# Value biases folded into the output biases, and an expert bias added by VectorE: a two-layer attention and expert kernel

## The chip, the cores and the metric

The kernel runs on one core of one Trainium2 chip. Its time is the device time of one execution in microseconds (us); the median of three executions before the change is 1474.42 us (1471.33 to 1479.51).

## What is computed

Two layers, each a cross attention (16 heads of 16) and a feed-forward part, on x of 2048 rows of 256 and a context of 1601 rows of 256, all in fp32. Cut to what matters here:

```python
# attention of a layer (layer 1 transposes its weights)
Q, K, V = q @ Wq + bq, k @ Wk + bk, v @ Wv + bv        # v is the context
attn = softmax(Q K^T / sqrt(16) with mask)
out = (attn @ V) @ Wo + bo
# feed-forward part of layer 0: eight experts, one per row, 256 rows each at most
gate, idx = max(softmax(x @ Wr + br)), argmax(...)
h = relu(expert_in @ W1[e] + b1[e])
eo = h @ W2[e] + b2[e]
# whole
x = x + attention0(layernorm(x));  x = x + experts0(layernorm(x))
x = x + attention1(layernorm(x));  x = x + heads1(layernorm(x))
```

A row of attn sums to one, so a bias bv that is the same in every row of V leaves attn @ V as that same bv, and `out` holds bv @ Wo once.

## The kernel before

The program is a row of stages, each a block of five instruction streams (TensorE, VectorE, ScalarE, GpSimd, SyncE) that meet only through semaphores; a stage begins when all streams of the one before have ended.

`prepare` makes queries, keys and values. It takes four blocks of rows: three with 512 rows of x and 512 of the context, and a last one with 512 of x and 65 of the context. In each block TensorE does, in this order: turn the context (L455, out a_pC), turn the normalised x (L455, out a_pX), the keys of layer 0 (`project(K0)`, L462, out a_pK), the values of layer 0 (`values(0)`), the keys of layer 1, the queries of layer 0 (L462, out a_pX), the values of layer 1 (`values(1)`). `values` walks over the tiles of 128 context rows: two products of 128x256 (L470), and a third from the single row `brow` and a row of ones (L472) that adds bv. An fp32 product of the program stands as two matmul records in the trace, so a tile has four records of L470 and two of L472. ScalarE empties each result (L344, L356, L375, L377) and also turns the mask into bf16 (L363). VectorE cuts each key or query block into three bf16 parts (`cut`, L399 to L404), K0, K1 and then Q, and after that does the statistics of the next block of x (L169, L174); GpSimd takes the root, and VectorE normalises (L178), which the next turn of x waits for. After the last block TensorE counts the mask (L501) and VectorE reads a flag from the counts, by which the first attention takes its way.

`router` closes the first attention and picks experts. SyncE issues in this order: the routing weights and bias (L706, L707), the sums of the attention (L590), the output bias as a copy in all partitions (`t.bo`, L591), Wo (L593). VectorE takes the reciprocal of the sums (L616), SyncE writes it out and loads it back spread (L596, L612) with the numerators and x. VectorE multiplies (L622), TensorE does the product with Wo into `t.pa` (L654), GpSimd adds `t.bo` to x (L638), VectorE adds the product (L629).

`experts` runs eight experts with every buffer double. SyncE loads the rows xs and W1 of expert e once the hidden product of expert e-2 is done, and W2, b1 and b2 of e once its second product (e-2) is done. TensorE's round: the hidden product of e (L925), the turn of the rows of e+1 (`turn`, L917), which waits for the loads of e+1, then the second product of e: for both halves two products (L935) and one from the single row b2 and a row of ones (L936). ScalarE applies relu and b1 between (L891), VectorE copies the turned rows (L900) and the result (L907), GpSimd stores it.

`Closing` closes the second attention while it runs. SyncE loads its copy of the layer-1 output bias `t.bo` in `weights` at u == 1, and GpSimd adds it to x.

Of the kernel before, what the change touches and what calls it, by code (L numbers as in the profile page):

```python
# [14 lines left out]
FP32 = mybir.dt.float32  # L15
# [192 lines left out]
def prepare(nc, m, d, mask, fast):  # L208


    with ExitStack() as ctx:
# [10 lines left out]
        brow = sb("brow", [1, 2, D], FP32)  # L222
# [45 lines left out]
        def _(sp):  # L268
# [30 lines left out]
            for l in range(2):  # L299
                sp.dma_start(brow[0:1, l, :], d[f"L{l}_xattn_bv"].rearrange("(a n) -> a n", a=1)).then_inc(w_in, 16)  # L300
# [38 lines left out]
        def _(act):  # L339
# [30 lines left out]
            act.wait_ge(w_in, 16 * 8)  # L370
# [65 lines left out]
        def _(pe):  # L436
# [11 lines left out]
            pe.wait_ge(w_in, 16 * 8)  # L448
# [17 lines left out]
            def values(l, tiles, rows):  # L466
                for j in range(tiles):
                    to = pC[0:rows, j // 2, (j % 2) * D:(j % 2 + 1) * D]
                    for c in range(DC):
                        nc.tensor.matmul(to, cT[:, c, j * P:j * P + rows], w[f"wv{l}"][:, c, :],  # L470
                                         start=c == 0, stop=False)
                    last = nc.tensor.matmul(to, m.ones[0:1, 0:rows], brow[0:1, l, :], start=False, stop=True)  # L472
                last.then_inc(v_done, 1)
# [196 lines left out]
def router(nc, m, d, causal):  # L670


    with ExitStack() as ctx:
# [9 lines left out]
        br = sb("br", [1, E1], FP32)  # L683
        rank = sb("rank", [P, NT, E1], FP32)
# [7 lines left out]
        consts, own, zeroed = sem("consts"), sem("own"), sem("zeroed")  # L692
        logits, l_ready, lowered, expd = sem("logits"), sem("l_ready"), sem("lowered"), sem("expd")
# [10 lines left out]
        @block.sync  # L704
        def _(sp):
            sp.dma_start(wr[:], d["L0_ffn_Wr"].rearrange("(k p) n -> p k n", p=P)).then_inc(t.w_in, 16)  # L706
            sp.dma_start(br[:], d["L0_ffn_br"].rearrange("(a n) -> a n", a=1)).then_inc(t.w_in, 16)  # L707
            t.weights(sp)
            for p in range(NB // 2):
                t.load(sp, p)  # L710
            sp.wait_ge(consts, CONSTS)
            sp.dma_start(d["slots_in"].rearrange("(p n) d -> p n d", p=P),
                         zero[:].unsqueeze(1).to_broadcast([P, T // P, D])).then_inc(zeroed, 16)
            sp.wait_ge(zeroed, 16)
            ones_beside_shift(sp, m, causal, m.k, m.k_ones)
            sp.wait_ge(m.k_ones, 16 * 2 * len(m.k))

        @block.gpsimd
        def _(pool):
            pool.wait_ge(t.b_in, 16)  # L720
            for p in range(NB // 2):
                t.gpsimd(pool, p)
            pool.wait_ge(zeroed, 16)
            for j in range(NT):
                pool.wait_ge(slotted, j + 1)
                nc.gpsimd.indirect_dma_start(
                    out=d["slots_in"], out_offset=bass.IndirectOffsetOnAxis(ap=m.slots[:, j:j + 1], axis=0),
                    in_=rows[:, j, :], in_offset=None, bounds_check=T - 1, oob_is_err=False,
                ).then_inc(scattered, 16)
            pool.wait_ge(scattered, 16 * NT)  # L730
# [13 lines left out]
        def _(dve):  # L744
# [7 lines left out]
            t.invert(dve)  # L752
            V.memset(zero[:], 0.0).then_inc(consts, 1)
# [38 lines left out]
        def _(pe):  # L792
            pe.wait_ge(t.w_in, 16 * 3)
            for p in range(NB // 2):
# [20 lines left out]
def experts(nc, m, d):  # L815

    with ExitStack() as ctx:
# [7 lines left out]
        w1, w2, b1, b2, xs, xsT, hT, eo, pT, ph, pe_ = [], [], [], [], [], [], [], [], [], [], []  # L825
        for b in range(2):
# [3 lines left out]
            b2.append(sb(f"b2{b}", [1, D], FP32))  # L830
# [12 lines left out]
        eo_free = sem("eo_free")  # L843
# [14 lines left out]
        def _(sp):  # L858
# [3 lines left out]
            def body(p, b, e):  # L862
# [9 lines left out]
                sp.dma_start(b2[b][:], d["L0_ffn_b2"][bass.ds(e, 1), :]).then_inc(second_in[b], 16)  # L872
# [12 lines left out]
        @block.scalar  # L885
        def _(act):
            def body(p, b, e):
                act.wait_ge(hidden, e + 3)
                act.wait_ge(second_in[b], (p + 1) * (16 * 3))
                for k in range(DC):  # L890
                    ins = nc.scalar.activation(hT[b][:, k, :], ph[b][:, k * CAP:(k + 1) * CAP], ACT.Relu,  # L891
                                               bias=b1[b][:, k:k + 1])
                ins.then_inc(hT_ready, 1)
            both(act, body)

        @block.vector
        def _(dve):
# [4 lines left out]
            def body(p, b, e):  # L902
# [4 lines left out]
                nc.vector.tensor_copy(eo[b][:].rearrange("p k c -> p (k c)"), pe_[b][:]).then_inc(copied, 1)  # L907
# [4 lines left out]
        def _(pe):  # L912
# [8 lines left out]
            def body(p, b, e):  # L921
# [9 lines left out]
                pe.wait_ge(second_in[b], (p + 1) * (16 * 3))  # L931
                for j in range(SC):
                    to = pe_[b][:, j * D:(j + 1) * D]
                    for c in range(DC):
                        nc.tensor.matmul(to, hT[b][:, c, j * P:(j + 1) * P], w2[b][:, c, :], start=c == 0, stop=False)  # L935
                    last = nc.tensor.matmul(to, m.ones[0:1, :], b2[b][:], start=False, stop=True)  # L936
# [153 lines left out]
class Closing:  # L1090
# [8 lines left out]
    WEIGHTS = 3 + HC  # L1099
# [30 lines left out]
    def weights(t, sp, u):  # L1130
# [4 lines left out]
        elif u == 1:  # L1135
            with nc.allow_non_contiguous_dma(reason="a bias as a column"):
                sp.dma_start(t.bm[:], d["L1_ffn_bm"].rearrange("(k p) -> p k", p=P)).then_inc(t.w_in, 16)
            sp.dma_start(t.bo[:], d["L1_xattn_bo"].rearrange("(a n) -> a n", a=1).to_broadcast([P, D])
                         ).then_inc(t.w_in, 16)
# [1075 lines left out]
def program(nc, d, out):  # L2215
# [10 lines left out]
    with ExitStack() as ctx:  # L2226
# [12 lines left out]
        router(nc, m, d, causal)  # L2239
# [29 lines left out]
```

## Time and profile before

| | |
|---|---|
| three executions | median 1474.42 us, 1471.33 to 1479.51 |
| the profiled execution | 1474.41 us, of it a span of 1472.9 us |
| TensorE | 1170.2 us busy, 79% of the span, 6868 records |
| VectorE | 832.2 us, 56% |
| ScalarE | 800.5 us, 54% |
| GpSimd | 276.5 us, 19% |

The profile gives, by stage: `prepare` from 0 to about 140 us, the first attention to about 354, the router to about 484, the experts to about 546, the gathering of their results to about 629, then the second attention and the last experts to the end. Busy time of an engine is a share over all of these; what sets the end of one stage is read from the timeline of that stage, where each row has the start, the time, the engine, the line, the operation (out<-in), the count, and in brackets how long the engine had been idle and for whom.

### The profile page before, as it was taken

What the parts mean: (1) busy time and instruction counts of PE and PEld (TensorE: products, weight loads), DVE (VectorE), ACT (ScalarE), POOL (GpSimd) and SP (SyncE); (2) the same over time, 40 slices, a digit from 0 to 9 for tenths busy, and PEclk for the clock granted to TensorE, in tenths of its full rate; (3) what the DMA queues carried; (4) which work ended last, traced back from release to release, by engine and by line L of the source; (5) the groups of instructions that cost most, each with busy time, mean ns of one, the idle gap of its engine ahead of it and who ended that gap; (6) DMA issues with size and microseconds to landing.
All of it is one profiled execution on the core that took longest, in us unless ns stands there. A gap on an engine that the chain in (4) does not pass through costs nothing. (4 is left out here: it accounts for less than half of the span.)

```text
span 1472.9 us, 19209 instructions
## 1 busy us (share of the span) xinstructions
PE 1170.2 (79%) x6868; PEld 416.8 (28%) x6870; DVE 832.2 (56%) x1222; ACT 800.5 (54%) x1294; POOL 276.5 (19%) x320
## 2 busy tenths in 40 slices
PE   6986888884372662378889889999897889998897
PEld 4443122221372441122233222222221112222222
DVE  2544777770422123555767888778811665656655
ACT  3342477774000001124456566667586887778786
POOL 3000000000304114022123333215143010204100
PEclk9987799998665796657799999999998999999999
DMA  5673121211600431424252223223204935522550
GB/s 195 212 219 86 40 72 49 75 44 52 206 15 18 137 111 26 170 71 98 67 107 69 61 54 93 55 55 64 44 19 107 219 64 134 110 68 62 129 122 15
DMA packets 102616, 133.09 MB, mean 90 GB/s; under 512 B 25785, under 2 KB 84320, under 8 KB 98424
## 3 DMA queue, kind: packets, MB, share of 16 engines
q1 hardware_dynamic: 96696, 119.56, 31.7%
q0 software_dynamic: 5824, 12.30, 3.2%
q8 instruction: 55, 0.90, 0.3%
q14 instruction: 41, 0.34, 0.1%
HBM read 93.72 MB, written 40.51 MB: 91 GB/s over the span
## 5 line engine op out<-in xcount | busy, mean ns | idle before, releaser
L1754 ACT ACTIVATE t_prob<-t_s 128x512 f32<-128x512 f32 (+4 forms) x848 | 419.3, 564 | 202.3 <-PE t_s L1877 199.5
L1802 DVE TENSOR_REDUCE t_part_max<-t_m 128x2 f32<-128x1024 f32 (+3 forms) x448 | 440.2, 1030 | 139.3 <-PE t_m L1935 90.5
L2101 ACT ACTIVATE x_hm<-x_pu,x_b 128x1024 f32<-128x1024 f32 x256 | 271.3, 1111 | 58.6 <-PE x_pu L2154 58.6
L1895 PE MATMUL t_o<-t_prob,t_vo 128*32 128x512 f32 (+4 forms) x1696 | 215.9, 582 | 8.4 <-ACT t_prob L1754 5.1
L1877 PE MATMUL t_s<-q,k 98*128 98x512 bf16 (+8 forms) x592 | 171.6, 375 | 4.4 <-ACT t_prob L1754 4.1
L2154 PE MATMUL x_pu<-x_h,x_w 32*128 32x512 f32 x1024 | 150.6, 658 | 29.8 <-ACT x_hm L2101 26.6
L2126 DVE SCALAR_TENSOR_TENSOR x_we<-x_pe,x_b,x_wb 128x512 f32<-128x512 f32 x120 | 89.9, 749 | 113.5 <-PE x_pe L2165 113.2
L2165 PE MATMUL x_pe<-x_hm,x_w 128*32 128x512 f32 x1024 | 138.4, 613 | 7.0 <-DVE x_we L2126 5.7
L1935 PE MATMUL t_m<-k,q 48*128 48x512 bf16 (+4 forms) x640 | 112.0, 369 | 38.9 <-PEq L101 18.0
L2132 DVE TENSOR_TENSOR x_acc<-x_acc,x_we 128x512 f32<-128x512 f32 x120 | 94.3, 786 | 4.1
L1877 PE MATMUL t_s<-q,fast_k 99*128 99x512 bf16 (+3 forms) x256 | 79.6, 397 | 3.4 <-ACT t_prob L1754 3.2
L2154 PEld LDWEIGHTS x_pu<-x_h,x_w 32*128 32x128 f32 x1024 | 41.0, 187 | 130.4 <-ACT x_hm L2101 119.5
L1935 PEld LDWEIGHTS t_m<-k,q 48*128 48x128 bf16 x640 | 29.4, 94 | 169.7 <-DVE t_part_max L1802 100.2
L1877 PEld LDWEIGHTS t_s<-q,k 98*128 98x128 bf16 (+2 forms) x592 | 47.5, 101 | 99.5 <-ACT t_prob L1754 63.3
L1935 PE MATMUL t_m<-fast_k,q 49*128 49x449 bf16 x256 | 44.7, 385 | 25.6 <-DVE t_part_max L1802 11.6
L1741 POOL TENSOR_SCALAR_AFFINE_SELECT t_prob<-t_prob 128x512 f32<-128x512 f32 (+1 forms) x52 | 33.1, 638 | 128.5 <-ACT t_prob L1754 128.5
L1895 PEld LDWEIGHTS t_o<-t_prob,t_vo 128*32 128x32 f32 (+1 forms) x1696 | 34.1, 109 | 74.8 <-issue 50.7
L891 ACT ACTIVATE f_hT<-f_ph,f_b 128x256 f32<-128x256 f32 x16 | 6.7, 471 | 86.0 <-PE f_ph L925 86.0
L2165 PEld LDWEIGHTS x_pe<-x_hm,x_w 128*32 128x32 f32 x1024 | 20.4, 108 | 107.3 <-ACT x_hm L2101 84.5
L666 PE MATMUL g_pa<-ident,g_xn 128*128 128x128 f32 x32 | 7.3, 420 | 48.7 <-DVE g_xn L537 48.7
L1715 POOL COPY t_vo<-v 128x768 f32<-128x768 f32 (+1 forms) x20 | 14.6, 729 | 157.1 <-PE t_o L1895 156.9
L1762 ACT COPY t_neg_rows<-t_s 32x128 bf16<-32x128 bf16 x32 | 8.1, 253 | 64.6 <-PE t_s L1905 64.4
(227 smaller groups left out, 1150.6 us busy)
## 6 DMA issues: line engine op xcount, KB each, us to landing
x_wb<-w_t SPq DMA_DIRECT2D x128, 256.0 KB, 11.8
sums<-t_osb SPq DMA_DIRECT2D x32, 256.0 KB, 2.3
q<-q_first SPq DMA_DIRECT2D x64, 96.0 KB, 2.3
q<-q_other SPq DMA_DIRECT2D x64, 96.0 KB, 2.3
k_other<-a_parts SPq DMA_DIRECT2D x12, 384.0 KB
f_w<-in_L_ffn_W SPq DMA_DIRECT2D x16, 256.0 KB, 3.4
a_mraw<-in_mask_Bx1xSxS_bk POOLq DMA_DIRECT2D x4, 800.5 KB, 6.6
k_first<-a_parts SPq DMA_DIRECT2D x12, 256.0 KB
```

The source lines that it names most:

```text
L1715: nc.gpsimd.tensor_copy(vo[l % 2][:, lo:hi, :, 0:DH], m.v[layer][:, lo:hi, at].rearrange("p k (h r) -> p k h r", r=DH)).then_inc(s.v_in, 1)
L1741: nc.gpsimd.affine_select(out=late, in_=late, compare_op=ALU.is_ge, fill=0.0, base=0, pattern=[[0, HU], [1, P]], channel_multiplier=-1).th ...
L1754: nc.scalar.activation(prob[w % path.pbufs][0:rows, h, c:], scores[r % RING][0:rows, c:], ACT.Exp, scale=DH ** -0.5).then_inc(s.ring_free, 1)
L1802: nc.vector.tensor_reduce(part_max[:, :, pair, t, part], mx[g % 2][:, :, 0:end - c], AXIS.X, ALU.max).then_inc(s.taken, 1)
L1877: last = nc.tensor.matmul(ps, k[path.turn[u] % path.kslots][whole, h, at:at + rows], q[u % QSLOTS][whole, h, c:], start=True, stop=not pat ...
L1895: last = nc.tensor.matmul(out[32 * head:32 * head + 32, c:], vo[path.turn[u] % 2][0:rows, kt, head, :], prob[w % path.pbufs][0:rows, h, c: ...
L1935: last = nc.tensor.matmul(mx[g % 2][:, par, 0:end - c], q[u % QSLOTS][rows, 2 * par + pair, t * P:(t + 1) * P], k[path.turn[u] % path.kslo ...
L2101: nc.scalar.activation(hm[n % HB][:], pu[n % RING][:], ACT.Gelu, bias=hw.b1[:, e:e + 1]).then_inc(active, 1)
L2126: V.scalar_tensor_tensor(out=weighed_[e % 2][:] if e else to[:], in0=pe_[:], scalar=hw.b2[:, e:e + 1], in1=wb[c][:, e, :], op0=ALU.add, op ...
L2132: V.tensor_tensor(to[:], to[:], weighed_[e % 2][:], ALU.add).then_inc(summed, 1)
L2154: last = nc.tensor.matmul(to, hw.w1[a * HD:(a + 1) * HD, e, :], hw.h[a * HD:(a + 1) * HD, i, c, :], start=True, stop=True)
L2165: last = nc.tensor.matmul(pe_[a * HD:(a + 1) * HD, :], hw.w2[:, e, :], hm[(2 * g + a // 2) % HB][:, a % 2 * TB:(a % 2 + 1) * TB], start=Tr ...
```

## The change

The single row `brow` and its products in `values` are gone. In the router SyncE also loads both bv as columns and the output bias of layer 1 (into the `t.bo` of `Closing`, which no longer loads it); VectorE spreads the columns to 128 wide, TensorE does four products with Wo of each layer into the second `t.pa`, and VectorE adds the results to the two output biases. GpSimd and TensorE wait for that (`bo_ready`). In the experts, all eight b2 are loaded at once as a copy in all partitions, and VectorE adds b2 while it takes the result out of PSUM.

```diff
@@ prepare
-        brow = sb("brow", [1, 2, D], FP32)
-            for l in range(2):
-                sp.dma_start(brow[0:1, l, :], d[f"L{l}_xattn_bv"].rearrange("(a n) -> a n", a=1)).then_inc(w_in, 16)
                     for c in range(DC):
-                        nc.tensor.matmul(to, cT[:, c, j * P:j * P + rows], w[f"wv{l}"][:, c, :],
-                                         start=c == 0, stop=False)
-                    last = nc.tensor.matmul(to, m.ones[0:1, 0:rows], brow[0:1, l, :], start=False, stop=True)
+                        last = nc.tensor.matmul(to, cT[:, c, j * P:j * P + rows], w[f"wv{l}"][:, c, :],
+                                                start=c == 0, stop=c == DC - 1)
@@ router, SyncE, behind wr and br
+            with nc.allow_non_contiguous_dma(reason="biases as columns"):
+                for l in range(2):
+                    sp.dma_start(bv[:, l, :], d[f"L{l}_xattn_bv"].rearrange("(k p) -> p k", p=P)).then_inc(bv_in, 16)
+            sp.dma_start(bo1[:], d["L1_xattn_bo"].rearrange("(a n) -> a n", a=1).to_broadcast([P, D])).then_inc(bo1_in, 16)
             t.weights(sp)
@@ router, GpSimd
-            pool.wait_ge(t.b_in, 16)
+            pool.wait_ge(bo_ready, 2)
@@ router, VectorE
             t.invert(dve)
+            dve.wait_ge(bv_in, 32)
+            V.tensor_copy(bv_wide[:], bv[:].unsqueeze(3).to_broadcast([P, 2, DC, P])).then_inc(bv_ready, 1)
+            dve.wait_ge(bv_made, 1)
+            dve.wait_ge(t.b_in, 16)
+            dve.wait_ge(bo1_in, 16)
+            for layer, bo in enumerate((t.bo, bo1)):
+                V.tensor_tensor(bo[:], bo[:], t.pa[1][:, 0, layer * D:(layer + 1) * D], ALU.add).then_inc(bo_ready, 1)
             V.memset(zero[:], 0.0).then_inc(consts, 1)
@@ router, TensorE
             pe.wait_ge(t.w_in, 16 * 3)
+            pe.wait_ge(bv_ready, 1)
+            for l, wo in enumerate((t.wo, m.wo1)):
+                for c in range(DC):
+                    last = nc.tensor.matmul(t.pa[1][:, 0, l * D:(l + 1) * D], bv_wide[:, l, c, :], wo[:, c, :],
+                                            start=c == 0, stop=c == DC - 1)
+            last.then_inc(bv_made, 1)
+            pe.wait_ge(bo_ready, 2)
@@ experts
+        b2 = sb("b2", [P, E1, D], FP32)
-                sp.dma_start(b2[b][:], d["L0_ffn_b2"][bass.ds(e, 1), :]).then_inc(second_in[b], 16)
+            sp.dma_start(b2[:].rearrange("p e n -> p (e n)"), d["L0_ffn_b2"].rearrange("(o e) n -> o (e n)", o=1)
+                         .to_broadcast([P, E1 * D])).then_inc(b2_in, 16)
             both(sp, body)
-                nc.vector.tensor_copy(eo[b][:].rearrange("p k c -> p (k c)"), pe_[b][:]).then_inc(copied, 1)
+                nc.vector.tensor_tensor(eo[b][:], pe_[b][:].rearrange("p (k c) -> p k c", k=SC),
+                                        b2[:, bass.ds(e, 1), :].to_broadcast([P, SC, D]), ALU.add).then_inc(copied, 1)
+            dve.wait_ge(b2_in, 16)
             take(0, 0)
-                        nc.tensor.matmul(to, hT[b][:, c, j * P:(j + 1) * P], w2[b][:, c, :], start=c == 0, stop=False)
-                    last = nc.tensor.matmul(to, m.ones[0:1, :], b2[b][:], start=False, stop=True)
+                        last = nc.tensor.matmul(to, hT[b][:, c, j * P:(j + 1) * P], w2[b][:, c, :],
+                                                start=c == 0, stop=c == DC - 1)
@@ Closing.weights, u == 1
-            sp.dma_start(t.bo[:], d["L1_xattn_bo"].rearrange("(a n) -> a n", a=1).to_broadcast([P, D])
-                         ).then_inc(t.w_in, 16)
```

Where the order of instructions moves, it stands here as a listing of the program gives it (line, operation, out<-in, shape). TensorE in a block of `prepare`, before:

```order
L462 MATMUL a_pK<-a_cT,a_wk 128x512 x4
L470 MATMUL a_pC<-a_wv,a_cT 128x256 x2
L472 MATMUL a_pC<-a_brow,ones 128x256
L470 MATMUL a_pC<-a_wv,a_cT 128x256 x2
L472 MATMUL a_pC<-a_brow,ones 128x256
L470 MATMUL a_pC<-a_wv,a_cT 128x256 x2
L472 MATMUL a_pC<-a_brow,ones 128x256
L470 MATMUL a_pC<-a_wv,a_cT 128x256 x2
L472 MATMUL a_pC<-a_brow,ones 128x256
L462 MATMUL a_pK<-a_cT,a_wk 128x512 x4
```

and the same place now:

```order
L459 MATMUL a_pK<-a_cT,a_wk 128x512 x4
L467 MATMUL a_pC<-a_wv,a_cT 128x256 x8
L459 MATMUL a_pK<-a_cT,a_wk 128x512 x4
L459 MATMUL a_pX<-a_xT,a_wq 128x512 x4
```

The four single-row products between the keys of the two layers are gone; the rest keeps its order.

SyncE's queue at the start of the router, before (e_ and r_ are tiles of the router, w_bo is the output bias that `Closing` uses):

```order
L706 DMA r_wr<-in_L_ffn_Wr 128x2x8
L707 DMA r_br<-in_L_ffn_br 1x8
L590 DMA e_sums<-sums 128x1x256
L591 DMA e_bo<-in_L_xattn_bo 128x256
L593 DMA e_wo<-in_L_xattn_Wo 128x2x256
```

and now:

```order
L706 DMA r_wr<-in_L_ffn_Wr 128x2x8
L707 DMA r_br<-in_L_ffn_br 1x8
L710 DMA r_bv<-in_L_xattn_bv 128x2x1 x2
L711 DMA w_bo<-in_L_xattn_bo 128x256
L586 DMA e_sums<-sums 128x1x256
L587 DMA e_bo<-in_L_xattn_bo 128x256
L589 DMA e_wo<-in_L_xattn_Wo 128x2x256
```

The two loads of columns and the load of w_bo are new, and they stand ahead of the load of the sums.

SyncE's queue at the start of the experts now (f_b of 128x2048 is all of b2, f_b of 128x2x1 is b1):

```order
L890 DMA f_b<-in_L_ffn_b 128x2048
L869 UNCONDITIONAL_BRANCH
L869 ISA
L882 ISA
L882 DMA f_xs<-slots_in 128x2x256
L884 DMA f_w<-in_L_ffn_W 128x2x256
L886 DMA f_w<-in_L_ffn_W 128x2x256
```

The copy of all b2 stands ahead of the rows and W1 of the first expert; before, the queue began with those.

## Rows read from the trace of the kernel before

**Rows 1.** Timeline of TensorE, second block of `prepare`: start us, us, engine, line, operation.
```profile
53.19 1.03 PE L470 MATMUL a_pC<-a_wv,a_cT 128*128 128x256 f32 x4
...
54.77 1.13 PE L470 MATMUL a_pC<-a_wv,a_cT 128*128 128x256 f32 x4
55.83 0.69 PE L472 MATMUL a_pC<-a_brow,ones 1*128 1x256 f32 x2
56.45 1.13 PE L470 MATMUL a_pC<-a_wv,a_cT 128*128 128x256 f32 x4
...
59.82 3.70 PE L462 MATMUL a_pK<-a_cT,a_wk 128*128 128x512 f32 x8
```

**Rows 2.** Timeline, end of the same block: VectorE, and TensorE's next turn of x.
```profile
64.86 0.69 DVE L399 CAST a_parts<-a_kf 128x1024 bf16<-128x1024 f32 x1 [6.03 <-ACT a_kf L344]
...
72.80 1.40 DVE L169 BATCH_NORM_STATS2 a_stats<-a_xb 128x6 f32<-128x256 f32 x4
...
76.40 1.50 DVE L178 TENSOR_SCALAR a_xn<-a_xb,a_mv,a_rstd 128x256 f32<-128x256 f32 x4 [1.68 <-POOL a_rstd L188]
...
77.95 1.97 PE L455 MATMUL a_pX<-ident,a_xn 128*128 128x128 f32 x8 [1.25 <-DVE a_xn L178]
```

**Rows 3.** Timeline of TensorE, last block of `prepare`.
```profile
113.55 1.11 PE L472 MATMUL a_pC<-a_brow,ones 1*65 1x256 f32 x2
...
114.59 1.97 PE L462 MATMUL a_pK<-a_cT,a_wk 128*128 128x65 f32 x8
...
121.87 0.64 PE L472 MATMUL a_pC<-a_brow,ones 1*65 1x256 f32 x2
...
122.67 10.96 PE L501 MATMUL a_pK<-mask,a_ones_bf 128*128 128x512 bf16 x62 [0.16 <-issue]
```

**Rows 4.** Windows: us, busy by engine, TensorE's clock, DMA share, GB/s.
```profile
73.50:77.95 4.45, 1.97 (x8) 1.57 (x8) 2.58 (x11) 4.34 (x5) 2.07 (x3) 0.57 1.10 298
...
504.24:536.03 31.79, 28.99 (x121) 19.39 (x121) 6.92 (x10) 4.20 (x10) 3.61 (x5) 1.00 0.53 149
```

**Rows 5.** Timeline: bias columns in `prepare`, then the router; SPq is SyncE's queue.
```profile
7.79 0.98 SPq L303 DMA_DIRECT2D a_bcol<-in_L_xattn_bk  x2
...
359.20 0.61 SPq L590 DMA_DIRECT2D e_sums<-sums  x1
359.86 0.60 SPq L591 DMA_DIRECT2D e_bo<-in_L_xattn_bo  x1
...
362.28 1.75 DVE L616 RECIPROCAL e_sums<-e_sums 128x256 f32<-128x256 f32 x1 [29.70 <-DMA e_sums<-sums]
...
377.13 1.22 DVE L622 TENSOR_TENSOR e_num<-e_num,e_inv 128x1024 f32<-128x1024 f32 x1 [12.36 <-DMA e_inv<-inverses]
...
385.08 1.21 DVE L629 TENSOR_TENSOR x<-x,e_pa 128x1024 f32<-128x1024 f32 x1
```

**Rows 6.** Timeline, one round of the experts.
```profile
504.24 1.99 PE L925 MATMUL f_ph<-f_xsT,f_w 128*128 128x256 f32 x8
504.35 0.69 DVE L907 COPY f_eo<-f_pe 128x512 f32<-128x512 f32 x1 [3.24 <-PE f_pe L936]
...
506.07 0.60 PE L917 MATMUL f_pT<-ident,f_xs 128*128 128x128 f32 x4
...
507.33 1.12 PE L935 MATMUL f_pe<-f_w,f_hT 128*128 128x256 f32 x4 [0.66 <-ACT f_hT L891]
...
510.70 1.99 PE L925 MATMUL f_ph<-f_xsT,f_w 128*128 128x256 f32 x8
```

**Rows 7.** Timeline: the first turn of the experts, and one load of W1.
```profile
487.81 1.11 PE L917 MATMUL f_pT<-ident,f_xs 128*128 128x128 f32 x4 [32.05 <-DMA f_w<-in_L_ffn_W]
...
506.97 0.44 SPq L866 DMA_DIRECT2D f_w<-in_L_ffn_W  x1
```

**Rows 8.** The tile f_w (W1 and W2): its loads, from issue to landing.
```profile
DMA to landing us min/median/max: 3.0/3.4/4.2
```

**Rows 9.** DMA from 1232 to 1272 us: x_wb, 8 KB runs copied to 32 partitions each.
```profile
DMA packets 1539, 8.43 MB, mean 211 GB/s; under 512 B 512, under 2 KB 512, under 8 KB 512
```

More of the change, by code:

```diff
@@ L369, in _ @@
                 nc.scalar.copy(dst[:], pK[i % 2][:, :, 0:D]).then_inc(wT_sb, 1)
-            act.wait_ge(w_in, 16 * 8)
+            act.wait_ge(w_in, 16 * 6)
             def body(i, tiles, rows):
@@ L447, in _ @@
             pe.wait_ge(wT_sb, 4)
-            pe.wait_ge(w_in, 16 * 8)
+            pe.wait_ge(w_in, 16 * 6)
             pe.sem_inc(v_copied, 1)
@@ L667, in turn_block, with router @@
     return last
-def router(nc, m, d, causal):
+def router(nc, m, d, causal, bo1):
     with ExitStack() as ctx:
@@ L683, in router @@
         br = sb("br", [1, E1], FP32)
+        bv = sb("bv", [P, 2, DC], FP32)
+        bv_wide = sb("bv_wide", [P, 2, DC, P], FP32)
         rank = sb("rank", [P, NT, E1], FP32)
@@ L692, in router @@
         consts, own, zeroed = sem("consts"), sem("own"), sem("zeroed")
+        bv_in, bo1_in, bv_ready, bv_made, bo_ready = (
+            sem("bv_in"), sem("bo1_in"), sem("bv_ready"), sem("bv_made"), sem("bo_ready"))
         logits, l_ready, lowered, expd = sem("logits"), sem("l_ready"), sem("lowered"), sem("expd")
@@ L824, in experts @@
         SC = CAP // P
-        w1, w2, b1, b2, xs, xsT, hT, eo, pT, ph, pe_ = [], [], [], [], [], [], [], [], [], [], []
+        w1, w2, b1, xs, xsT, hT, eo, pT, ph, pe_ = [], [], [], [], [], [], [], [], [], []
+        b2 = sb("b2", [P, E1, D], FP32)
         for b in range(2):
@@ L829, in experts @@
             b1.append(sb(f"b1{b}", [P, DC], FP32))
-            b2.append(sb(f"b2{b}", [1, D], FP32))
             xs.append(sb(f"xs{b}", [P, SC, D], FP32))
@@ L842, in experts @@
             sem("turned"), sem("xsT_ready"), sem("hidden"), sem("hT_ready"), sem("made"), sem("copied"))
-        eo_free = sem("eo_free")
+        eo_free, b2_in = sem("eo_free"), sem("b2_in")
         block = ctx.enter_context(nc.Block())
@@ L888, in body @@
                 act.wait_ge(hidden, e + 3)
-                act.wait_ge(second_in[b], (p + 1) * (16 * 3))
+                act.wait_ge(second_in[b], (p + 1) * (16 * 2))
                 for k in range(DC):
@@ L930, in body @@
                 pe.wait_ge(hT_ready, e + 1)
-                pe.wait_ge(second_in[b], (p + 1) * (16 * 3))
+                pe.wait_ge(second_in[b], (p + 1) * (16 * 2))
                 for j in range(SC):
@@ L1098 @@
     CONSTS = 1 + E2
-    WEIGHTS = 3 + HC
+    WEIGHTS = 2 + HC
     TOP, DEN, BEST = range(3)
@@ L2238, in program @@
         m.clear_semaphores(nc)
-        router(nc, m, d, causal)
+        router(nc, m, d, causal, tail.bo)
         experts(nc, m, d)
```

## Prediction

> **What bounds the kernel now.** I read the timeline of the three stages that the diff touches, since a busy share over the whole span says nothing of them; the rest of the program keeps its instructions and should only move.
>
> In `prepare` the reader should see two chains. TensorE works almost without a break from one product to the next: a tile of values takes 56.45 - 54.77 = 1.68 us, and of it the single-row product of bv has 56.45 - 55.83 = 0.62 us, four tiles take 59.82 - 53.19 = 6.63 us [rows 1]. But the block does not end with TensorE. VectorE begins to cut K1 at 64.86, when ScalarE has emptied it, and from there cuts K1 and Q without a pause to 72.80; statistics, root and normalisation take it to 77.95, when TensorE turns x of the next block [rows 2]. So what stands on the path is: turn of x, K0, `values(0)`, K1, and then 77.95 - 64.86 = 13.09 us of VectorE and GpSimd. Queries and `values(1)` lie beside those 13 us.
>
> In the router the path is the load of the sums, the reciprocal at 362.28, its way out and back, and the first multiplication at 377.13 [rows 5]: loads, with TensorE and VectorE idle before them (VectorE 12.36 us).
>
> In the experts TensorE sets the round: hidden product at 504.24, turn at 506.07, second product at 507.33, next round at 510.70, 6.46 us [rows 6], with a full clock and 28.99 of 31.79 us busy [rows 4].
>
> **`prepare`.** Removed: two single-row records in each of 24 full tiles and two tiles of 65 rows. For the price of values without them I take the hidden product of the experts, eight records of the same 128x256 with nothing between: 506.07 - 504.24 = 1.83 us, 0.229 each [rows 6]. Sixteen records are then 3.66 us in place of 6.63, a saving of 2.97 us per call. `values(0)` counts in three blocks: 3 x 2.97 = 8.9 us. `values(1)` counts nothing in these: with K1 and Q at 3.70 us each [rows 1] it would end near 67.9, and the turn of x would come at 75. Is VectorE late then? K1 reaches it 2.97 us earlier, when it has long been idle (6.03 us, [rows 2]), and the cuts behind it keep their length; so the turn of x, too, is 2.97 us earlier.
>
> In the last block both calls are on TensorE's path to the mask counts: 114.59 - 113.55 = 1.04 and 122.67 - 121.87 = 0.80 us [rows 3], together 1.8 us.
>
> What can be given back is clock. Between the end of the values and the turn of x TensorE has 4.45 us with 1.97 us of work, and its clock in that stretch is 0.57 of full, so it has fallen to the lower level, 1.2 GHz [rows 4]. After the change this gap is longer by some 3 us. Bounds: nothing, since it falls already, to K0, values and K1 all at half speed (a rival, below). I take 1.0 us in all, near the lower end, since the fall and the recovery are there before as well. `prepare`: -8.9 - 1.8 + 1.0 = -9.7 us.
>
> The two issues for brow go from SyncE's queue at the start; nothing waits for them last, so nothing.
>
> **Router.** Added ahead of the sums are three issues. Two loads of columns take 0.98 us, by the same kind of load in `prepare`; a bias copied to all partitions takes the distance of the sums' issue from the next, 359.86 - 359.20 = 0.66 us [rows 5]. The sums are issued 1.6 us later, and nothing hides that: the reciprocal waits for them. Their data also stands behind 128 KB of w_bo and the columns' pieces. Bounds: 1.6 us, and 1.6 plus the whole 3.1 us from the sums' issue to the reciprocal once more (362.28 - 359.20), 4.7. I take 1.9, near the lower end, because data of that size is short beside its fixed latency.
>
> The folding itself: a spread of 128x512 on VectorE like the copy of that size (0.69 us), eight records on TensorE (1.83 us, twice that at half clock), two additions of 128x256, a quarter of 1.21 us each [rows 5, 6]. Some 5 us behind the reciprocal, which ends near 366; GpSimd, TensorE and VectorE are wanted at 377.13 + 1.9 = 379. Cover of about 8 us, so nothing; what is queued behind VectorE's wait (fills for tables) is wanted later still. If the cover is gone, each us over counts. In `Closing` the load is one issue less, and early: nothing.
>
> **Experts.** Removed per expert: two single-row products. The second product goes from 510.70 - 507.33 = 3.37 us to the eight plain records' 1.83 [rows 6]: -1.54, eight times, -12.3 us. The addition on VectorE in place of the copy: half of 1.21 us for 128x1024 out of PSUM [rows 5] against 0.69 us; nothing, and VectorE is idle most of the round.
>
> Added: 1 MB of b2 ahead of the first loads. The first turn waits for those [rows 7]. The nearest row is x_wb, also 8 KB runs copied from DRAM into many partitions: 211 GB/s [rows 9]. 1,048,576 bytes at that rate are 5.0 us. Bounds: 3.5 us at the 298 GB/s of the window in [rows 4], and 6 with an issue of 0.6 and a slow start. I take 5.0, since that row has the same kind of transfer.
>
> The Trainium skill, "DMA: Bandwidth & Descriptors", section "Bandwidth", lists 6.15 us for a load of 1 MB and asks for loads of at least that size. By it the term would be 6.2 and the sum 1.2 us higher; no run here has shown such a load yet.
>
> Then the round is 1.83 + 1.26 + 1.83 = 4.9 us, and the loads of W1 become the next thing that is late. Issued at 506.97, 0.90 us behind the hidden product's end, W1 is needed one round after that end [rows 6, 7]; with a landing of 3.0, median 3.4, at most 4.2 us [rows 8] it is there after 3.9, 4.3, 5.1 us. Mostly in time, now and then late by 0.2 us. Bounds: nothing, and rival B. I add 0.4 us for all rounds. Experts: -12.3 + 5.0 + 0.4 = -6.9 us.
>
> **Sum.** -9.7 + 1.9 - 6.9 = -14.7 us on 1474.41 us of the profiled execution, which is the median of the runs to 0.01 us. **1460 us**, 1.0% faster.
>
> **Rivals.**
>
> A. All values count: VectorE is not what ends a block. Then `values(1)` saves another 8.9 us, 1451 us. Against it: VectorE's unbroken run from 64.86 to 72.80. Chance 0.07.
>
> B. Loads set the experts' round. The loads of expert e+2 start 0.9 us behind the hidden product of e, and its own hidden product comes 4.9 us behind its turn, so two rounds cannot be shorter than 4.9 + 0.9 + landing. With a landing of 5.4 us by contention that is 11.2, a round of 5.6 us and not 4.9: 6 rounds, 4 us back, 1464 us. For it: as many bytes in three quarters of the time. Against it: 4.2 was the longest landing. Chance 0.16.
>
> C. In `prepare` the clock falls in the longer gap and stays low until K1 is through, in blocks two and three: K0 (3.7), values (3.7) and K1 (3.7) cost double, 11 us a block at most, 22 in all: 1481 us, no change within 0.5%. For it: 0.57 in the gap. Against it: before, the values of the second block run at full clock, as four records in 55.83 - 54.77 = 1.06 us show beside the experts' 1.83 for eight, so the clock was back by then. Chance 0.05. A router that loses 7 us to the new loads would end in the same band, at 1467 or so, 0.04.
>
> D. Slower: the clock in the experts' loop. If TensorE, with less work and late loads, falls to 1.2 GHz there, hidden product, turn and second product cost 1.83 + 0.60 + 1.83 = 4.3 us more a round, 9.2 in place of 6.46: 7 rounds make it 19 us slower than before, with b2's 5.0 us 24, and in all 1474.4 - 9.7 + 1.9 + 24 = 1491 us. It decides from the point at which the clock is low for more than half of the rounds. Against it: 1.00 in the loop [rows 4], and after the change still 4.3 us of work in 4.9. Chance 0.04.
>
> The Trainium skill, "TensorE: Matmul & The Clock Gate", section "What's actually happening", states that "the default state is throttled, and activity releases the throttle." That rule speaks against taking work from TensorE where another engine sets the pace, as in C and D; the trace agrees in the gap of [rows 4].
>
> **How the numbers follow.** Forecast 0.64, A 0.07, B 0.16, C and the slow router 0.09, D 0.04. A measurement of this kernel tells about 0.5% from no change, 7.4 us. Below 1467 lie A, B and nearly all of the forecast: faster 0.85. Same 0.11 (C, and the forecast's upper edge), slower 0.04. The range takes in the forecast's bounds (b2 at 3 to 6, router at 1.6 to 4.7, values by 0.2 us a call), A's edge and B: 1450 to 1468; what is left out is C, D and half of A.
>
> **What would show it.** In the profile after: values of a full block in about 3.6 us, the turn of x some 3 us sooner after that of the block before, and still behind VectorE's normalisation; the reciprocal about 2 us later behind the router's start; the first turn of the experts about 5 us later behind its stage's start, rounds of 4.8 to 5.0 us with a clock of 1.00. A block that ends with TensorE, a round that waits for W1, or a clock of 0.50 through K0 to K1 would make the terms wrong, as A, B and C say; a round of 9 us would be D.

## The result, and the profile after

| | before | after |
|---|---|---|
| four executions each | median 1476.97 us (1471.33 to 1482.39) | median 1447.88 us (1447.17 to 1448.98) |
| ratio, with its 95% interval | 1 | 0.9835 (0.9804 to 0.9867) |
| span of the profiled execution | 1472.9 us | 1445.7 us |

The ratio is a gain of 24 us on the median that the prediction started from, 0.9835 x 1474.42 = 1450.1 us; the two medians alone differ by 29.1 us, the two profiled spans by 27.2. Forecast were 14.7 us. By the interval of the ratio the gain is 19.6 to 28.9 us: the sign is certain, and the forecast's size is not in it.

Where the time went, by stage. A stage runs from its first instruction to that of the next (the first attention starts with the clearing of its tile t_vo, the router and the experts with their first loads). "Before again" and "after again" are second profiled executions of the same two kernels, from the experiments below.

| us | before | before again | after | after again |
|---|---|---|---|---|
| `prepare` | 140.3 | 137.7 | 129.0 | 126.2 |
| `router` | 125.9 | 123.2 | 126.9 | 127.1 |
| `experts` | 63.0 | 63.1 | 53.7 | 53.7 |
| both attentions, gathering, last experts (not touched) | 1143.7 | 1139.8 | 1136.2 | 1136.2 |

The first pair alone gives -11.3, +1.0, -9.4 and -7.5 us; the second pair -11.5, +3.9, -9.4 and -3.6. `prepare` and the experts come out alike in both pairs, the router and the code that is not touched do not. So a difference of 3 us in one stage of one pair is not yet a finding, and for these two the experiments are needed.

**`prepare`.** TensorE in the second block after the change; each row has start us, us, engine, line, operation, and in brackets how long the engine had been idle and for whom:

```profile
44.43 1.97 PE L452 MATMUL a_pX<-ident,a_xn 128*128 128x128 f32 x8 [5.23 <-DVE a_xn L178]
46.19 5.65 PE L459 MATMUL a_pK<-a_cT,a_wk 128*128 128x512 f32 x8
51.68 3.62 PE L467 MATMUL a_pC<-a_wv,a_cT 128*128 128x256 f32 x16
55.13 3.60 PE L459 MATMUL a_pK<-a_cT,a_wk 128*128 128x512 f32 x8
...
73.16 1.97 PE L452 MATMUL a_pX<-ident,a_xn 128*128 128x128 f32 x8 [5.21 <-DVE a_xn L178]
74.92 4.94 PE L459 MATMUL a_pK<-a_cT,a_wk 128*128 128x512 f32 x8
```

The values take 55.13 - 51.68 = 3.45 us, and [rows 1] had 6.63 for them. VectorE from the end of that block, the same timeline:

```profile
60.07 0.69 DVE L396 CAST a_parts<-a_kf 128x1024 bf16<-128x1024 f32 x1 [2.74 <-ACT a_kf L341]
...
68.01 1.40 DVE L169 BATCH_NORM_STATS2 a_stats<-a_xb 128x6 f32<-128x256 f32 x4
...
71.60 1.50 DVE L178 TENSOR_SCALAR a_xn<-a_xb,a_mv,a_rstd 128x256 f32<-128x256 f32 x4 [1.67 <-POOL a_rstd L188]
```

From the first cut to the next turn of x it is 73.16 - 60.07 = 13.09 us, to the hundredth what [rows 2] gave before (77.95 - 64.86). So `values(1)`, which lies beside it, gave nothing, and the saving of `values(0)` came through whole to VectorE. But the block itself went from 30.45 to 73.16 - 44.43 = 28.73 us, 1.7 us shorter and not 3.2. The rest is in the block's head. The same two rows of before:

```profile
47.50 1.97 PE L455 MATMUL a_pX<-ident,a_xn 128*128 128x128 f32 x8 [2.14 <-DVE a_xn L178]
49.26 4.09 PE L462 MATMUL a_pK<-a_cT,a_wk 128*128 128x512 f32 x8
```

From the turn of x to the values it was 53.19 - 47.50 = 5.69 us, and it is 51.68 - 44.43 = 7.25: in this pair 1.6 us were given back, because K0, the same eight products, took 5.65 us and not 4.09. TensorE had been idle for 5.23 us ahead of the turn, where it had been for 2.14; that the longer gap is the reason does not follow yet, and e1 speaks against it. The windows of after show the clock there (us, busy by engine, TensorE's clock, DMA share, GB/s; the first is the gap, the second lies in the experts' loop):

```profile
69.00:73.16 4.16, 0.00 (x0) 0.00 (x1) 2.29 (x10) 1.57 (x2) 2.07 (x3) 0.72 1.09 322
488.52:520.00 31.48, 27.64 (x132) 22.55 (x131) 8.98 (x13) 5.88 (x14) 5.10 (x7) 1.00 0.64 191
```

The clock falls in the gap, as in [rows 4], and the turn and K0 start at the lower level, 1.2 GHz: the turn takes 1.97 us here, and 1.09 where the clock is full (e7). The last block, which answers to [rows 3]:

```profile
104.34 1.32 PE L467 MATMUL a_pC<-a_wv,a_cT 128*65 128x256 f32 x4
105.50 1.00 PE L459 MATMUL a_pK<-a_cT,a_wk 128*128 128x65 f32 x8
106.34 3.65 PE L459 MATMUL a_pX<-a_xT,a_wq 128*128 128x512 f32 x8
109.83 1.03 PE L467 MATMUL a_pC<-a_wv,a_cT 128*65 128x256 f32 x4
110.69 11.17 PE L497 MATMUL a_pK<-mask,a_ones_bf 128*128 128x512 bf16 x64
```

**Router.** SyncE's queue (SPq), the reciprocal, the folding and the first multiplication, as [rows 5]:

```profile
346.60 0.89 SPq L710 DMA_DIRECT2D r_bv<-in_L_xattn_bv  x2
347.54 0.47 SPq L711 DMA_DIRECT2D w_bo<-in_L_xattn_bo  x1
348.05 0.60 SPq L586 DMA_DIRECT2D e_sums<-sums  x1
...
351.83 1.75 DVE L612 RECIPROCAL e_sums<-e_sums 128x256 f32<-128x256 f32 x1 [30.91 <-DMA e_sums<-sums]
353.50 0.36 DVE L758 COPY r_bv_wide<-r_bv 128x512 f32<-128x512 f32 x1
...
354.00 2.05 PE L808 MATMUL e_pa<-e_wo,r_bv_wide 128*128 128x256 f32 x4 [14.26 <-DVE r_bv_wide L758]
...
358.08 0.41 DVE L763 TENSOR_TENSOR w_bo<-w_bo,e_pa 128x256 f32<-128x256 f32 x1
...
366.99 1.23 DVE L618 TENSOR_TENSOR e_num<-e_num,e_inv 128x1024 f32<-128x1024 f32 x1 [7.76 <-DMA e_inv<-inverses]
```

The new loads hold the sums back by 348.05 - 346.60 = 1.45 us. From the router's first load to the reciprocal it is 6.05 us (3.90 before). The folding runs from 353.50 to 358.49, and it is wanted at 366.99: 8.5 us of cover, nothing on the path.

**Experts.** The first loads and the first turn, and one round, as [rows 6, 7]:

```profile
472.65 0.35 SPq L890 DMA_DIRECT2D f_b<-in_L_ffn_b  x1
...
473.94 0.42 SPq L884 DMA_DIRECT2D f_w<-in_L_ffn_W  x1
...
479.43 1.12 PE L938 MATMUL f_pT<-ident,f_xs 128*128 128x128 f32 x4 [34.83 <-DMA f_w<-in_L_ffn_W]
...
493.17 1.89 PE L946 MATMUL f_ph<-f_xsT,f_w 128*128 128x256 f32 x8
...
495.09 0.42 PEld L938 LDWEIGHTS f_pT<-ident,f_xs 128*128 128x128 f32 x4 [0.43 <-DMA f_w<-in_L_ffn_W]
495.09 0.66 PE L938 MATMUL f_pT<-ident,f_xs 128*128 128x128 f32 x4
...
496.08 1.99 PE L956 MATMUL f_pe<-f_w,f_hT 128*128 128x256 f32 x8 [0.33 <-ACT f_hT L910]
...
497.91 1.89 PE L946 MATMUL f_ph<-f_xsT,f_w 128*128 128x256 f32 x8
498.30 0.69 DVE L926 TENSOR_TENSOR f_eo<-f_pe,f_b 128x512 f32<-128x512 f32 x1 [1.83 <-PE f_pe L956]
```

This round is 497.91 - 493.17 = 4.74 us, with a full clock; of the six, four are 4.65 us and one 4.73. VectorE's addition takes the 0.69 us of the copy in its place. PEld is TensorE's load of weights, and its row shows that this turn waited for a load of W1. The transfer of b2 and the tile f_w (W1 and W2), of the DMA view from 472 to 482 us and of the tile's own view:

```profile
f_b<-in_L_ffn_b SPq DMA_DIRECT2D x1, 1024.0 KB, 5.0
```

```profile
DMA to landing us min/median/max: 2.6/3.1/5.5
```

The long ones are the first four loads, behind b2, with 5.1 to 5.5 us; from 484 us on the landings are 2.6 to 3.9 us, no longer than in [rows 8]. One of the turns there waits for one, that of the round shown: it comes 1.92 us behind the start of its hidden product, where the rounds beside it have 1.73 and 1.72. The first turn stands 479.43 - 472.65 = 6.78 us behind the stage's first load, where it stood 487.81 - 484.28 = 3.53 before ([rows 7], and the first two loads of before):

```profile
484.28 0.40 SPq L864 DMA_DIRECT2D f_xs<-slots_in  x1
484.78 0.41 SPq L866 DMA_DIRECT2D f_w<-in_L_ffn_W  x1
```

### The profile page after: what moved, and what is told of

Same layout as the page of the kernel before. It is cut to its first block and busy times, and to the rows that moved or that the text cites. A ratio compares the mean times of both kernels' runs of the same rounds, so it can differ in the third digit from the quotient of the medians.

```text
span 1445.7 us, 19058 instructions
## 1 busy us (share of the span) xinstructions
PE 1131.6 (78%) x6794; PEld 406.3 (28%) x6794; DVE 833.1 (58%) x1225; ACT 800.0 (55%) x1294; POOL 276.1 (19%) x320
## 5 line engine op out<-in xcount | busy, mean ns | idle before, releaser
L641 ACT COPY e_xT<-e_pa 128x1024 f32<-128x1024 f32 x4 | 4.0, 1012 | 72.1 <-PE e_pa L662 72.1
```

## The experiments

They ran on three chips, each with executions of before beside them: e1 to e4 (before 1471.37 us, 1464.80 to 1481.59), e5 to e8 (before 1467.18, 1466.20 to 1471.60), e9 to e12 (before 1468.32, 1464.69 to 1480.48). A ratio is to these.

**e1: before again.** No edit: the kernel before once more, for the spread.

> The kernel before, once more and unchanged. In the changed kernel the stages that the diff does not touch (first attention, gathering, second attention, last experts) were together 7.5 us shorter than in the one profile of before (218.1 + 83.6 + 494.5 + 347.6 us there). Theory one, it is the spread of before from one execution to the next, with no cause in the change: a second profile of before has those stages shorter or longer by several us too, and its clock shares move with them. Theory two, the change brings it: the second profile has them within 1 us of the first.

1470.59 us, 0.9984 (0.9960 to 1.0007). The stages stand in the table above. Two things change how the first pair is read. The code that the change doesn't touch took 3.9 us less in this execution of the same kernel. And K0 of the second and third blocks:

```profile
46.00 1.97 PE L455 MATMUL a_pX<-ident,a_xn 128*128 128x128 f32 x8 [2.14 <-DVE a_xn L178]
47.76 5.49 PE L462 MATMUL a_pK<-a_cT,a_wk 128*128 128x512 f32 x8
...
77.85 1.09 PE L455 MATMUL a_pX<-ident,a_xn 128*128 128x128 f32 x8 [2.12 <-DVE a_xn L178]
78.78 5.29 PE L462 MATMUL a_pK<-a_cT,a_wk 128*128 128x512 f32 x8
...
108.48 1.97 PE L455 MATMUL a_pX<-ident,a_xn 128*128 128x128 f32 x8 [2.62 <-DVE a_xn L178]
```

K0 took 5.49 and 5.29 us here against 4.09 and 4.22 in the first execution, with the same instructions. The kernel before also pays for the clock, once more and once less. In e3 and e5 below, which keep the short gap of before, K0 takes 5.34 and 5.24, and 5.46 and 5.23 us: the first execution of before is the odd one. In the third block here the clock is even full up to the end of the gap, the turn takes 1.09 us, and the clock falls 1 us behind the gap's end, while TensorE works (windows of the gap, and from K0 on; columns as above):

```profile
75.74:77.85 2.11, 0.00 (x0) 0.00 (x0) 1.50 (x4) 2.11 (x3) 1.33 (x2) 1.00 1.09 381
...
78.78:84.07 5.29, 5.29 (x11) 2.27 (x10) 0.00 (x0) 1.01 (x1) 0.00 (x0) 0.68 0.90 279
```

Blocks of 29.59, 31.85 and 30.63 us are what the next ones are compared with.

**e2 and e3: one half of the change each.** e2 has the new `prepare` and router with the old experts; e3 the old ones with the new experts.

```diff
@@ e2: the change, with
+def experts(...):     # as before
@@ e3: the kernel before, with
+def experts(...):     # as in the change
```

> The values' biases folded as in the change, the experts as before. If the parts are independent: prepare 129 us in place of 140 (11 less), router 1 us longer, experts 63 us as before, in all about 10 us faster than before. If the gain of the experts depended on the router's part (b2 and the clock left by the folding), the sum of this run's gain and that of the run with the experts alone would miss the whole change's by several us.

> The experts' part alone, the rest as before. By my sum, mended by the profile after: the first turn 3.2 us later behind the stage's start, rounds of 4.65 us in place of 6.4, stage about 53.7 us in place of 63.0, in all 9 to 10 us faster. By the rival that the loads of W1 set the round: rounds of 5.3 us or more and W1's landing as what ends the wait before the turn; stage above 57 us.

e2: 1461.97 us, 0.9930 (0.9897 to 0.9963); `prepare` 127.1, router 127.8, experts 63.0 us. e3: 1458.10 us, 0.9904 (0.9876 to 0.9932); `prepare` 137.2, router 125.4, experts 53.8 us. The halves multiply to 0.9930 x 0.9904 = 0.9835, the whole change's ratio, so neither hides the other. The experts' stage is 9.3 us shorter in e3 than in e1, and the ratio says 14.1 us (10.0 to 18.2): the stage lies just below what the times say, and what makes up the rest is not shown.

**e4 and e5: the values of one layer only.** e4 keeps the row and its products for layer 0, so only `values(1)` is short; e5 keeps them for layer 1, so only `values(0)` is. Both have the new experts; the router folds the one layer that is without its row.

```diff
@@ values, e4 (e5: l == 1, l != 1)
-                                                start=c == 0, stop=c == DC - 1)
+                                                start=c == 0, stop=c == DC - 1 and l != 0)
+                    if l == 0:
+                        last = nc.tensor.matmul(to, m.ones[0:1, 0:rows], brow[:], start=False, stop=True)
```

> As the change, but values(0) keeps its single-row products, with the bias of layer 0 not folded: only values(1) is shorter. Theory one, the cuts of K1 and Q on VectorE end each block: three blocks keep 30.2 to 30.4 us from turn to turn, and only the last block is shorter, by 0.8 us or a little more; prepare 139 us. Rival A, all of the values count on TensorE: 3 us less from turn to turn, prepare near 131 us.

> As the change, but values(1) keeps its single-row products, with the bias of layer 1 not folded: only values(0) is shorter. Theory one, VectorE ends each block: the turns of x are as far apart as in the whole change (26.8, 28.7, 27.8 us) or nearer, since TensorE idles less before them and its clock falls for less time; prepare 129 to 131 us. Rival A: half of the gain, turns 29 us apart, prepare near 135 us.

e4: 1461.29 us, 0.9930 (0.9900 to 0.9960). e5: 1453.94 us, 0.9900 (0.9875 to 0.9924). The turns of x in e4, TensorE's timeline:

```profile
47.92 1.97 PE L454 MATMUL a_pX<-ident,a_xn 128*128 128x128 f32 x8 [5.23 <-DVE a_xn L178]
79.79 1.97 PE L454 MATMUL a_pX<-ident,a_xn 128*128 128x128 f32 x8 [5.21 <-DVE a_xn L178]
110.89 1.97 PE L454 MATMUL a_pX<-ident,a_xn 128*128 128x128 f32 x8 [5.71 <-DVE a_xn L178]
```

and in e5:

```profile
42.78 1.97 PE L454 MATMUL a_pX<-ident,a_xn 128*128 128x128 f32 x8 [2.15 <-DVE a_xn L178]
71.32 1.20 PE L454 MATMUL a_pX<-ident,a_xn 128*128 128x128 f32 x8 [2.12 <-DVE a_xn L178]
98.66 1.97 PE L454 MATMUL a_pX<-ident,a_xn 128*128 128x128 f32 x8 [2.62 <-DVE a_xn L178]
```

In e4 the blocks are 79.79 - 47.92 = 31.87 and 31.10 us, with 29.64 for the first: e1's to half a microsecond. TensorE finishes sooner and is idle the longer, 5.2 us in place of 2.1, for the same normalisation by VectorE. In e5 they are 28.54 and 27.34, with 26.31 for the first, which is all of the change's gain, and the idle time is as before. Rival A, by which all values count, is out: it needed some 3 us a block in e4. `prepare` is 139.3 us in e4 and 127.0 in e5, where 139 and 129 to 131 were expected.

**e6: the loads out of the way.** The columns and the output bias of layer 1 are loaded behind the sums, the bias and Wo, ahead of SyncE's wait for the reciprocal. The 1 MB of b2 is loaded in the router, behind the clearing of the slots, into a tile that outlives it.

```diff
@@ router, SyncE
-            (the loads of bv and bo1)
-            t.weights(sp)
+            t.weights(sp, late)
@@ weights, behind the load of Wo
+        late()            # the loads of bv and bo1
         sp.sem_inc(t.x_free, 2)
         sp.wait_ge(t.inverted, 1)
@@ router, SyncE, ahead of the wait for the cleared slots
+            sp.dma_start(m.b2[:].rearrange("p e n -> p (e n)"), ...).then_inc(m.b2_in, 16)
```

> As the change, but the columns of bv and the copy of the layer-1 output bias are loaded behind the sums, the output bias and Wo in the router, and all of b2 is loaded in the router's queue behind the zero fill, not at the start of the experts. If the order of the queue is what the router and the experts' start lost: reciprocal 3.9 us behind the router's start in place of 6.05, first turn of the experts 3.5 us behind the stage's start in place of 6.8, in all 5 us faster than the change. Rival, the loads are late wherever they stand (the folding itself or the data is the price): within 1 us of the change.

1439.32 us, 0.9797 (0.9772 to 0.9823). From the router's first load to the reciprocal it is 3.60 us (6.05 in after). The folding is not late for that: it ends at 353.93, and the first multiplication starts at 360.93. The first turn of the experts stands 3.52 us behind the stage's first load, and it is the same two rows as before the change:

```profile
467.65 0.42 SPq L887 DMA_DIRECT2D f_xs<-slots_in  x1
...
471.17 1.11 PE L941 MATMUL f_pT<-ident,f_xs 128*128 128x128 f32 x4 [32.02 <-DMA f_w<-in_L_ffn_W]
```

The experts take 49.9 us in place of 53.7. So b2's term was real, and was made by its place in the queue: the four executions with moved loads (e6, e8, e10, e12) have 49.9 to 50.1 us. The router's term shows in the reciprocal, 3.4 to 3.8 us behind the first load in these four and 5.6 to 6.1 in the seven with the loads ahead of the sums. In the whole stage it is less clear: 125.0, 128.0, 124.4 and 122.8 us in the four.

**e7: the gap filled.** Behind `values(1)`, in the three full blocks, six products of the identity with raw weights, whose result nothing reads, once ScalarE has emptied the queries.

```diff
                 values(1, tiles, rows)
+                if tiles > 1:
+                    pe.wait_ge(q_read, i + 2)
+                    for n in range(6):
+                        nc.tensor.matmul(pX[:, 0, :], m.ident[:], wraw[:, 0, 0:2, :]..., start=True, stop=True)
```

> As the change, with six products more per block on TensorE, behind values(1), whose results nothing reads. Theory, the clock: the gap of some 7 us before each turn of x lets TensorE fall to 1.2 GHz, and the turn and K0 behind it lose about 2 to 3 us a block by it: with the gap filled K0 takes 3.6 us in place of 5.65 and 4.94, turns 25.5 us apart, prepare 3 to 6 us shorter. Rival, the low clock there is hidden or comes all the same: prepare 129 us within 1 us.

1443.26 us, 0.9838 (0.9807 to 0.9869). The clock does not fall in the gap any more, and what stands behind it runs at the higher level, TensorE's timeline:

```profile
69.54 1.09 PE L452 MATMUL a_pX<-ident,a_xn 128*128 128x128 f32 x8 [1.52 <-DVE a_xn L178]
70.47 3.60 PE L459 MATMUL a_pK<-a_cT,a_wk 128*128 128x512 f32 x8
```

The turn takes 1.09 us and not 1.97, K0 3.60 and not 4.94 to 5.65. The second and third blocks are 25.85 and 25.64 us (28.73 and 27.82 in after), and `prepare` is 122.5. The first block, 26.35, gains nothing: its K0 had a full clock already (3.70 us in after). The time as a whole is no better than the change's 0.9835 on another chip, so the stage shows the gain and the time alone does not.

**e8: both.** e6 and e7 together.

> The moved loads and the filled gap together. If both theories hold and the parts are independent: 5 us and 3 to 6 us, together 8 to 11 us faster than the change, about 1438 us; with neither, the change's 1448 us.

1436.45 us, 0.9778 (0.9751 to 0.9805). `prepare` 119.9, experts 50.1 us. e6 and e8 differ by 2.9 us with intervals that overlap, so whether the filling is worth its place on top of e6 was asked once more.

**e9 to e12: the change, e6, e7 and e8 beside each other on one chip.** No new edits.

> The change itself on one chip with the three versions, for differences among them and a second look at the stages that the diff does not touch. Theory one, their 7.5 us of the first pair of profiles is spread: first attention, gathering, second attention and last experts together within the 1139 to 1145 us that two profiles of before, and those of the other kernels, show. Theory two, the change shortens them: again some 1136 us or less, and below every look of before. Time against before: 0.983 to 0.987, where my terms mended by the profiles (prepare -11, router +2, experts -9.5, nothing else) give 18 to 19 us of 1470.

> The moved loads beside the change on the same chip. By the profiles so far (experts 3.8 us shorter than in the change, first multiplication of the router 2.9 us sooner): 5 to 7 us faster than the change. Rival, the time gained in the router is lost again in waits behind it: 4 us or less.

> The filled gap beside the change on the same chip. By the turns of x (26.4, 25.9, 25.6 us apart in place of 26.8, 28.7, 27.8): 5 us faster than the change. Rival, the gain in prepare is given back behind it, as its one look with a router of 128.5 us may say: 2 us or less.

> Both beside the change on the same chip. If the two add up: 10 to 12 us faster than the change; if one gives back what the other gains, no better than the moved loads alone.

| | median (lowest to highest) us | ratio (95%) | `prepare` | router | experts | not touched |
|---|---|---|---|---|---|---|
| e9, change | 1448.38 (1444.73 to 1451.40) | 0.9852 (0.9816 to 0.9888) | 126.2 | 127.1 | 53.7 | 1136.2 |
| e10, loads moved | 1439.91 (1436.29 to 1451.50) | 0.9806 (0.9763 to 0.9849) | 127.3 | 124.4 | 49.9 | 1135.9 |
| e11, gap filled | 1443.95 (1436.80 to 1452.26) | 0.9815 (0.9772 to 0.9858) | 121.4 | 127.5 | 53.6 | 1146.4 |
| e12, both | 1434.94 (1430.79 to 1445.33) | 0.9770 (0.9727 to 0.9813) | 121.9 | 122.8 | 50.1 | 1138.6 |

By the medians, moving the loads gives 8.5 us, filling 4.4 and both 13.4, where 5 to 7, 5 and 10 to 12 were expected. The intervals of neighbours overlap, so the order of the four rests on the stages, where the terms come back: experts 3.8 and 3.7 us shorter in e10 and e12, `prepare` 4.9 and 4.3 us shorter in e11 and e12. The windows of e9 and of e11 show the same gap and what is behind it, without and with filling (columns as above):

```profile
67.00:71.06 4.06, 0.00 (x1) 0.01 (x1) 2.19 (x9) 1.46 (x2) 2.07 (x3) 0.67 1.10 340
71.06:78.50 7.44, 7.44 (x21) 4.66 (x22) 0.00 (x0) 1.86 (x3) 0.00 (x0) 0.72 0.85 252
```

```profile
66.00:70.05 4.05, 2.53 (x12) 1.32 (x11) 2.18 (x9) 1.55 (x2) 2.07 (x3) 1.00 1.09 330
70.05:75.00 4.95, 4.95 (x19) 2.98 (x20) 0.00 (x0) 1.40 (x2) 0.00 (x0) 1.00 1.03 327
```

The column "not touched" holds the same code in all four, and reaches from 1135.9 to 1146.4 us. e8 and e12 are the fastest kernel of this study, 2.2 to 2.3% faster than before.

## Why the prediction was right, and where it was not

The sign, and what sets the end of each stage, were right; b2's term had its mechanism wrong, and the size of the whole was too small. The gain was forecast at 14.7 us, and the ratio gives 24, with 19.6 as the lower end of its interval. The median after, 1447.88, lies 2 us below the range's lower end; by the ratio it is 1450.1, inside by 0.1 us, and that is luck. Step by step:

- **"`values(0)` counts in three blocks"** at 2.97 us each: right in kind, shown by e4 and e5, and a little small. With e1 and e9, whose K0 took much the same (3.70, 5.49, 5.29 and 3.70, 5.35, 4.80 us), the blocks are 3.28, 3.42 and 2.96 us shorter (29.59, 31.85, 30.63 to 26.31, 28.43, 27.67), 9.7 in place of 8.9; the values alone are 3.18 us shorter in each. The price was read from eight records that end in another kind of product, 1.83 us or 0.229 each; sixteen in a row take 3.45 us, 0.216 each.
- **"`values(1)` counts nothing in these"**: right. In e4, which has it alone, no block is shorter than in e1 (29.64, 31.87, 31.10 against 29.59, 31.85, 30.63).
- **The last block, 1.8 us**: right against e1 (from the last turn of x to the end of the stage 29.25 us, and 27.48 in e9), and each call gives half of it: 28.37 in e4, 28.34 in e5. The first pair shows 31.92 to 28.02, 3.9 us, since that execution of before had K1 there at 1.97 us and Q at 4.72, against 1.11 and 3.65 in e1.
- **The clock given back, 1.0 us**: the longer gap gives back less. From the turn of x to the values, blocks two and three together, e1, e3 and e5 with the short gap have 13.2, 13.0 and 13.1 us, and the six executions with the long gap (after, e2, e4, e6, e9, e10) 13.2 to 13.8, 13.4 in the mean: some 0.3 us. The first pair shows 2.3 (7.25 + 6.54 = 13.79 for 5.69 + 5.82 = 11.51), since its execution of before, the one that the prediction read, had the clock back sooner than any other without filling. Rival C is out: the clock is back by the values, 3.62 us for sixteen records in both blocks. What the step did not see is how much stood there to be taken: against the change beside it, filling gives 28.43 - 25.85 = 2.6 and 27.67 - 25.64 = 2.0 us for the two blocks. The Trainium skill, "TensorE: Matmul & The Clock Gate", section "What's actually happening", has activity release the throttle; the filled gap agrees, a clock of 1.00 in place of 0.67 to 0.72.
- **`prepare` as a whole** was -9.7, and is -11.3 and -11.5 in the two pairs.
- **Router, +1.9 us**: the reciprocal is 2.15 us later in the first pair, the first multiplication 2.46. For the stage as a whole, three executions without the folding have 125.9, 123.2 and 125.4 us, the seven with all loads ahead of the sums (after, e2, e4, e5, e7, e9, e11) 125.6 to 128.5: means of 124.8 and 127.1, 2.3 us, inside the bounds of 1.6 and 4.7. The four with moved loads have a mean of 125.0, so the folding itself cost nothing that shows, with 8.5 us of cover where 8 were forecast; why e8 has 128.0 stays open.
- **"I take 5.0" for b2, -6.9 us for the experts**: here is the first part of the miss. The transfer took 5.0 us from its issue to its landing, as estimated, but the first turn came only 6.78 - 3.53 = 3.25 us later. The step added the transfer's whole time to the wait. But the first loads run in part beside b2's transfer: the first load of W1 was issued 473.94 - 472.65 = 1.29 us behind the stage's first, 0.50 before, and from its issue to the turn it is 5.49 us, 3.03 before; 0.79 and 2.46 make up the 3.25. Over seven executions each way the first turn stands 6.9 and 3.6 us behind the stage's first load. The bounds, 3.5 to 6, were too high for the same reason. By the Trainium skill's 6.15 us for 1 MB ("DMA: Bandwidth & Descriptors", section "Bandwidth"), measured there on a load issued by GpSimd, the estimate was 6.2; the trace has 5.0 us for the transfer, which SyncE issued, and the path 3.25.
- **The round, 4.9 us**, is (516.59 - 488.52)/6 = 4.68, and was 6.35 on the mean of six (497.95 to 536.03); the first round, at the lower clock, went from 8.24 to 7.12 us. The products taken out are worth 1.1 + 6 x 1.67 + 1.5 = 12.7 us, forecast 12.3. **Late loads, 0.4 us**, came once, and as read: late by 0.2 us, in a round 0.1 us longer than most. Rival B is out with rounds of 4.65 to 4.74 us, and D with a clock of 1.00 in the loop. So the stage is at -9.4, and 2.5 us of the miss are here, 1.75 of them b2's.
- **The code that is not touched, forecast 0**: -7.5 us in the first pair, -3.6 in the second. Three executions without the folding have 1143.7, 1139.8 and 1140.1 us, nine with all of it 1135.9 to 1146.4, with a middle value of 1136.5; e4 and e5, which fold one layer, have 1140.1 and 1147.1. Some 3.6 us of the gain may lie here, or be how these few executions fell; e11's 1146.4 with the same code shows that one execution says nothing. The only instruction of the change in these stages is a load less in `Closing`, beside the second attention; that takes 491.4 to 494.5 us in the three executions with the load and 487.5 to 493.9 in the eleven without. The ranges overlap, the load was not tried by itself, and the cause stays open.

The stages that the change touches give -11.4 + 2.3 - 9.4 = -18.5 us, where -14.7 was forecast: 1.7 of the 3.8 us lie in `prepare`, 2.5 in the experts, and 0.4 go the other way in the router. The rest up to the ratio's 24 us is the open point above and the spread of the executions: the second measurement, e9, has 0.9852, 21.7 us, with 16.4 as its lower end. So a sum of stages of 18.5 us lies within one interval and 1.1 us below the other.

## What to carry to other kernels

Before a saving on the busiest engine is counted, find which engine's work stands last ahead of the next block: here one of two equal calls was worth 3.3 us a block, the other nothing, and a version with one of them alone shows it. A large load put ahead of a stage's first loads cost less here than its own transfer, 3.25 of 5.0 us, since they ran in part beside it, and nothing that shows once it stood in the queue of the stage before. Where TensorE waited for another engine and began at the lower clock, the same products ran faster once the gap held work that nobody needs; look at what stands behind a gap before calling it idle.

## What the runs showed of the hardware that was not expected

- The same eight products of K0 behind the same gap took 4.09 us in one execution of the kernel before, 5.49 in another, and 3.60 in a version with the gap filled. When the higher clock is granted again is not fixed by the program alone, and neither is when it falls: in one block it fell in the gap, in another (the third of e1, which is 1.00 up to 78.85 and 0.52 from there to 79.35) 1 us after its end, while TensorE worked.
- Two programs whose VectorE does the same work had the same 13.09 us from the first cut to the next turn, while TensorE's part from the turn to the values moved by 1.4 us between executions of one kernel (5.69 and 7.09). In `prepare` VectorE is the steady clock to compare by.
- A load of 1 MB, 8 KB to each of 128 partitions, landed 5.0 us after its issue, and the four loads of W1 and W2 issued within 5 us behind it took 5.1 to 5.5 us each, where the loop's loads took 2.6 to 3.9.
